# SyncE holds the first weight loads until the context of batch 0 has landed

**Trace summary.** How to read it: one execution, slowest core, us unless ns; L and a number is a source line. 1 busy time by engine, 2 the same in 40 slices (tenths; PEclk the granted TensorE clock), 3 DMA queues, 4 the chain that set the end, 5 groups by cost and what they waited for, 6 DMA issues and landing times.

```text
span 70.6 us, 1299 instructions; the slowest of 8 cores (69.3 to 70.6 us)
## 1 busy us (share of the span) xinstructions
PE 63.8 (90%) x478; PEld 60.3 (85%) x478; DVE 46.9 (66%) x101; ACT 39.1 (55%) x67; POOL 39.2 (56%) x38
## 2 busy tenths in 40 slices
PE   0079999999999999999999999999999999999940
PEld 0067786379999999999999999999999999999930
DVE  0075116844298997999999999978989394730040
ACT  3502446279999995999068879575263843120000
POOL 4023002899999999999999999999100000000000
PEclk9999999999999999999999999999999999999999
DMA  0966899999999989999503140000000000000012
GB/s 0 242 76 122 274 322 281 262 325 306 360 322 344 348 261 366 283 347 355 182 9 94 59 147 1 0 0 0 9 0 0 0 0 0 0 0 9 0 57 92
DMA packets 4758, 10.34 MB, mean 146 GB/s; under 512 B 784, under 2 KB 1552, under 8 KB 4752
## 3 DMA queue, kind: packets, MB, share of 16 engines
q1 hardware_dynamic: 4464, 10.00, 46.7%
q10 hardware_dynamic: 288, 0.26, 1.1%
HBM read 9.99 MB, written 0.26 MB: 145 GB/s over the span
## 4 chain that ended last, share of the span: by engine, by line
PE 88%; DMA 4%; DVE 3%; POOL 1%; issue 1%
PE gu_ps L380 49%; PE out_ps L394 24%; PE gu_ps L298 5%; DMA x_sb<-in_x 4%; PE gu_ps L312 3%; PE gu_ps L319 2%; PE out_ps L337 1%; PE out_ps L305 1%; POOL rstd L721 1%; DVE xn L549 1%; DVE stats L532 1%; PE out_ps L326 1%; DVE y_sb L711 1%; PE out_ps L346 0%; PE gu_ps L405 0%
## 5 line engine op out<-in xcount | busy, mean ns | idle before, releaser
L380 PE MATMUL gu_ps<-xnt_s,gu_s 128*128 128x256 f32 x288 | 36.4, 284 | 0.0
L380 PEld LDWEIGHTS gu_ps<-xnt_s,gu_s 128*128 128x128 f32 x288 | 35.2, 192 | 0.0
L717 POOL TENSOR_TENSOR gu_s<-gu_raw,gu_s 128x512 fp32r<-128x512 f32 x24 | 33.4, 1425 | 0.0
L394 PE MATMUL out_ps<-down_s,hid_s 128*128 128x256 f32 x144 | 18.6, 283 | 0.0
L394 PEld LDWEIGHTS out_ps<-down_s,hid_s 128*128 128x128 f32 x144 | 17.9, 192 | 0.0
L436 ACT CAST gu_s<-gu_raw 128x1024 fp32r<-128x1024 f32 (+1 forms) x13 | 12.6, 980 | 0.0
L529 DVE TENSOR_TENSOR down_s<-down_raw,down_s 128x512 fp32r<-128x512 f32 x12 | 11.8, 1006 | 0.0
L477 ACT CAST hid_s<-gu_ps 128x512 fp32r<-128x512 f32 x10 | 5.9, 587 | 7.5 <-DVE gu_ps L659 7.4
L467 ACT ACTIVATE gu_ps<-gu_ps 128x512 f32<-128x512 f32 x10 | 5.9, 589 | 5.2 <-PE gu_ps L380 5.2
L651 DVE TENSOR_TENSOR gate_w<-gu_ps,cw 128x512 f32<-128x512 f32 x10 | 6.8, 680 | 2.2 <-ACT gu_ps L467 2.2
L659 DVE TENSOR_TENSOR gu_ps<-gu_ps,gate_w 128x512 f32<-128x512 f32 x10 | 7.0, 698 | 1.0 <-PE gu_ps L380 0.8
(11 more groups left out here) (69 smaller groups left out, 38.0 us busy)
## 6 DMA issues: line engine op xcount, KB each, us to landing
gu_raw<-in_gu SPq DMA_DIRECT2D x11, 512.0 KB, 10.8
down_raw<-in_down SPq DMA_DIRECT2D x12, 256.0 KB, 11.1
gu_raw<-in_gu SPq DMA_DIRECT2D x2, 256.0 KB, 6.5
ctx_sb<-in_ctx SPq DMA_DIRECT2D x2, 128.0 KB, 3.8
x_sb<-in_x SPq DMA_DIRECT2D x1, 128.0 KB, 3.1
x_sb<-in_x ACTq DMA_DIRECT2D x1, 128.0 KB, 3.4
out<-y_sb SPq DMA_DIRECT2D x1, 128.0 KB, 1.7
out<-y_sb ACTq DMA_DIRECT2D x1, 128.0 KB, 1.8
```

The costliest lines, as they stand in the source:

```text
L380: last = nc.tensor.matmul(out[:, tile * TOK:(tile + 1) * TOK], gu_weights(s, i, m, half, tile), xnt_s[:, j, m, :], start=(n == 0), stop=(n ...
L394: last = nc.tensor.matmul(out_ps[:, t, 0:H], hid_s[:, s % HID_S_SLOTS, i, at:at + P], down_part(s, j)[:, tile * H:(tile + 1) * H], start=( ...
L717: return nc.gpsimd.tensor_tensor(out, whole, hi.bitcast(F32), ALU.subtract)
```

**Old kernel.**

- time, median of 2 runs: 72.28 us (72.09 to 72.46)
- profiled execution: 72.44 us, span 70.6 us on the slowest core, core 1
- spans of cores 0 to 7: 69.5, 70.6, 69.4, 70.5, 69.5, 69.7, 69.3, 70.0 us
- TensorE matmul busy: 63.8 us (90%)
- TensorE weight load busy: 60.3 us (85%)
- VectorE, ScalarE, GpSimd busy: 46.9, 39.1, 39.2 us
- read from HBM per core: 9.99 MB

**Reference program.**

```python
def xattn(Q, K, V):                     # Q = layernorm(x), K = V = ctx, all (16, 128, 256)
    s = sigmoid(einsum('bdn,bdm->bnm', Q, K) / sqrt(128))
    return einsum('bvn,bnm->bvm', V, s)

x = x + xattn(layernorm(x), ctx, ctx)
h = layernorm(x)
probs = softmax(h @ gate_weight.T)      # 32 experts
topv, topi = top_k(probs, 8)            # weights under TAU = 0.05 dropped (one kept as fallback), renormalised
for e in range(32):                     # inner size 96
    g, u = split(h @ gate_up[e].T)
    acc += (silu(g) * u) @ down[e].T * combine[:, e]
x = x + acc
```

**Patch.** SyncE issues x of batch 0 and both ctx loads as before. It then waits on the semaphore that the DMA of ctx of batch 0 raises, and only after that issues gu of step 0, gw, alpha and all that follows. Nothing else is altered.

```diff
             sp.dma_start(x_sb[:, 0, :], x_d[0]).then_inc(x_loaded[0], 16)
             for b in range(BPC):
                 sp.dma_start(ctx_sb[:, b, :], ctx_d[b]).then_inc(ctx_loaded[b], 16)
+
+            sp.wait_ge(ctx_loaded[0], 16)
             load_gu(0)
             sp.dma_start(gw_sb[:], gw_d).then_inc(gw_loaded, 16)
             sp.dma_start(alpha[:], alpha_d.to_broadcast((P, 1))).then_inc(alpha_loaded, 16)
```

**Effect.** The kernel now needs 0.93% more time.

The change makes the kernel slightly slower: ratio 1.0093 to the kernel before, 95% interval [1.0063, 1.0122], which on 72.3 us is 0.67 us, or about 73.0 us. The medians of all executions are 72.49 us before (26) and 73.61 us after (27). The loss may be somewhat larger than the ratio says: over the executions under 76 us alone the medians are 72.48 us before (24) and 73.39 us after (23), 0.91 us apart. It is real, and it stays inside 2% either way.

A forecast was written before the change was run, and what follows sets the result against it. The prediction took TensorE to bound the kernel, by its own work at the start and full from 15 us, with loads far ahead. Its sum was 0, perhaps 0.1 to 0.2 us, giving 72.4 us, within 71.8 to 73.3 us.

The forecast's parts named there:

- No gain from an earlier ctx: At the start TensorE's own work, begun at 3.96 us with x, makes the chain; ctx landing sooner gives nothing.
- The length of the hold: SyncE is released between about 4.5 and 5.5 us; the first gu load leaves 2.4 to 3.4 us later than 2.1 us.
- gw and step 0 have enough slack: gw lands by 11.8 to 12.8 us, wanted at 13.12; gu 0 halves at 11.1 to 12.6, their cast read at 13.35.
- Later gu tiles were ahead by 2 us and more: Gate and up weight tiles after step 0 were taken to have at least 2 us of slack.
- The sum: 0 on the slowest core, with perhaps 0.1 to 0.2 us for a wait that just shows.
- Losses of fast cores stay hidden: Fast cores run 1.1 us earlier with less slack; a loss there up to 1.1 us hides under the slowest core.
- The way to a slower end: Cold restart lands gw or gu 0 1.5 us late, holding the second normalisation: 73.9 us; over 2% slower had chance 0.12.

**Why the prediction was right in its verdict and low in its time.**

The main cause of the measured loss: the hold starts the weight stream 1.6 to 2.0 us later, and on some cores the stream then stalls where the small loads of the gate weights (gw) and of alpha (128 reads of 4 bytes) stand ahead of the gate and up weights of steps 1 and 2. These land up to 4 us later than before (step 2 at 16.5 us on the slowest core, for 12.5 to 13.7 us on all cores before), and ScalarE casts them late. TensorE then waits for the combine weights, 0.9 and 1.5 us on the two cores whose alpha landed 4.0 and 3.1 us behind gw; these are the two slowest cores. The number that shows it: with alpha issued behind the gate and up weights of step 3 the kernel takes 0.9985 [0.9956, 1.0014] of the time before with the hold and 0.9989 [0.9954, 1.0024] without it, where the hold with alpha in place takes 1.0093 [1.0063, 1.0122].

- **No gain from an earlier ctx: right.** The prediction said that TensorE's own work makes the start, so ctx could land sooner for nothing. ctx of batch 0 landed at 3.7 to 4.1 us, for 3.9 to 4.4 us before, and nothing came of it: on five cores the chain of work that ended last still begins with x and TensorE's own work, and on the three others it begins with the hold.
- **The length of the hold: too long by about 1 us.** The prediction released SyncE between 4.5 and 5.5 us and had the first weight load leave 2.4 to 3.4 us later. It took the median landing of both ctx loads, 3.8 us, while the hold waits for the first alone, which took 3.2 us on the slowest core before. The first weight load left at 3.7 to 4.1 us, 1.6 to 2.0 us later. So the weights were late by less than the prediction granted, and there was a loss all the same.
- **gw and step 0 have enough slack: right.** It said that both land ahead of 13 us. gw landed at 8.1 to 9.9 us on the eight cores, and faster after issue (4.5 for 6.3 us on the slowest cores), as it expected with less ahead in the queue. It had reckoned with 11.8 to 12.8 us, so the shorter hold made this safer than it knew.
- **"Later gu tiles were ahead by 2 us and more": this step failed.** It holds on the slowest core, where step 2 landed 3.2 us ahead of ScalarE's cast; on core 6 it landed at 13.7 us for a cast that began at 14.3 us, 0.6 us ahead. And the step took for granted that what is issued 2 us later lands 2 us later. On the slowest core of the changed kernel step 2 took 10.18 us from issue to landing, where all cores of before took 8.1 to 9.2 us.
- **The sum: a term of 0 to 0.2 us, measured as 0.67 us.** The missing term is TensorE's wait for the combine weights. Its route was not in the prediction: ScalarE runs its instructions in order, and the router's exp stands behind the casts of steps 1 and 2. With the cast of step 2 moved behind the exp, that wait vanished on every core, and the ratio was 1.0055 [1.0021, 1.0089]; that fall isn't clear of noise, so the wait is shown and its share of the 0.67 us is not. What stayed shows as a wait of 0.6 to 0.7 us at the first down product on three cores. By the waits on the way it came through GpSimd, whose lo parts start behind the late cast of step 1.
- **Losses of fast cores stay hidden: right, and not enough.** Core 0 waited 0.8 us and still ended at 69.5 us. But the late loads also struck cores 3 and 7. Core 7 was late at the start too (step 0 began at 14.99 us), so its 0.9 us went straight to the end; core 3 began early (13.98 us) and ended at 71.1 us with its 1.5 us.
- **The way to a slower end: right in kind, wrong in place.** The prediction named a weight stream that restarts cold and lands 1.5 us late, but put its harm at gw. gw was on time; the stream sagged behind it. The named harm showed only with a longer hold (the first weights issued at 5.8 to 6.8 us, alpha moved): on one core gw landed at 12.0 us, VectorE's lo part of it ran from 12.3 to 13.4 us (it took 0.2 us before), and TensorE waited 1.3 us for the second normalisation. As for the clock, three of 30 executions of the changed kernel, at 75.2 to 75.4 us, have one or two cores with a mean granted clock of 0.975 to 0.977 and spans of 73.2 to 73.6 us. The longer hold gave the same mean on two cores, on which TensorE had idled. No trace of those three executions was kept, so their cause isn't shown.

The Trainium skill, DMA: Bandwidth & Descriptors, section "Rules for kernel authors", says that to overlap a load with compute one issues it early and waits on its semaphore late; by that rule the change is on the wrong side, and the measured ratio agrees, though with alpha moved the later issue cost nothing (0.9985). The same section says that transfers under 64 KB pay mostly overhead; here alpha's 0.5 KB took 8.0 us to land on the slowest core, where the 32 KB of gw took 4.5 us. Its section "Two DMAs through the same engine are not ordered" says that within one queue of one DMA engine descriptors start in order; the runs fit that, for the low stretch moved from 7 to 10 us (54 to 117 GB/s, core 7) to 13 to 15 us (152 and 21 GB/s, core 3) with alpha's place in the queue.

What stays open: why alpha stalls the stream, and why more so after the hold, since it stood in the same place before and landed at most 0.4 us behind gw. That alpha stalls it is read from the place of the low stretch, which moved with alpha, and not from the DMA engines themselves. Part of the sag needs no alpha: with the longer hold and alpha moved, a core still had microseconds at 51 and 55 GB/s, and with only steps 1 and later held, a core had 31, 25 and 41 GB/s after alpha had landed or nearly so. On one core of the changed kernel a wait of 0.8 us came from the later issue alone, hidden under the slowest core. Moving alpha also let steps 1 and 2 be issued 0.47 us sooner, and that was not tried apart; a run that held steps 1 and later until 5.8 to 6.8 us lost nothing (1.0007 [0.9971, 1.0043]), which speaks against issue time as the cause.

**What to carry to other kernels.**

Judge a delayed load by when each tile behind it lands against when its first reader comes, on every core and not only the slowest, and follow that reader's in-order engine to what stands behind it: here a late weight tile held up the router's exp. Keep tiny transfers that are needed late out of the front of the weight queue, and don't start that queue later than it can start: one tile had 0.6 us to spare on one core, which no average over the span shows.

**What the runs showed of the hardware that was not expected.**

- A queue with 512 KB loads issued and waiting can go silent. With the hold lengthened so that the first weights were issued at 6.4 us, a core moved 10, 1 and 4 GB/s in three microseconds, at a DMA share of 0.02 to 0.04. With alpha moved behind the weights of step 3 that stretch ran at 319, 348 and 320 GB/s, and a microsecond at 0 GB/s stood at 15 us, at alpha's new place.
- TensorE's clock fell after it had idled, in the run with the longer hold and alpha in its place. Core 7, two microseconds each; the columns are stretch, length, TensorE busy (matmuls), granted clock, share of the DMA engines, GB/s:

```profile
24.00:26.00 2.00, 0.25 (x3) 1.00 1.02 351
26.00:28.00 2.00, 1.44 (x12) 0.96 0.99 286
28.00:30.00 2.00, 2.00 (x11) 0.50 1.01 315
30.00:32.00 2.00, 2.00 (x14) 0.69 1.00 300
32.00:34.00 2.00, 2.00 (x19) 1.00 1.07 355
```

TensorE had waited 2.3 us for the combine weights, up to 26.56 us. After that the granted clock was 0.50, the lower of the two levels (1.2 GHz), at 28 to 30 us: 11 and then 14 matmuls where 19 is the rate at full clock, 13 too few, which at 2 us for 19 is an estimate of 1.4 us on top of the wait. Core 7 of the changed kernel, profiled execution, with 0.9 us of waiting, kept a mean clock of 0.998 over its span.
